# No bfloat16 copy of the expert weights: the second FFN gathers float32 rows, cast in the gather

### Which function is being tuned?

```python
def _L0_ffn_ref(x, router_w, router_b, w1, b1, w2, b2, sw1, sb1, sw2, sb2):
    # E, K, H = 64, 8, 256 experts; ES, HS = 2, 2048 shared experts
    xf = x.reshape(-1, d_)
    probs = softmax(xf @ router_w + router_b)
    tw, ti = top_k(probs, K)
    tw = tw / sum(tw)
    # for every expert e: acc += cw_e * (silu(xf @ W1 + B1) @ W2 + B2)
    routed, _ = scan(body, zeros_like(xf), (w1, b1, w2, b2, arange(64)))
    shared = sum(vmap(shared_mlp)(sw1, sb1, sw2, sb2))
    return routed + shared

x = L0_attn_hidden_states                       # (8, 2048, 1024) float32
x = x + 0.5 * ffn(layernorm(x))
x = x + attn(layernorm(x))                      # softmax over features, 64 landmarks
x = x + 0.5 * ffn(layernorm(x))                 # the same weights as the first
```

### What was edited?

The 32 casting DMAs of the weights, their semaphore and the DRAM tensor of the bfloat16 copy are gone, and so are the plan items that issue them. The weight gather of the second FFN has the float32 input as its source, with the cast to bfloat16 in the gather, as that of the first FFN has it.

```diff
 def make_plan():
-    casts = [("CAST", i) for i in range(32)]
-    def cast(n):
-        plan.extend(casts[:n])
-        del casts[:n]
...
-        plan.append(("CASTS", f))
-        cast(0 if f == 0 else 16)
...
     def attention():
-        cast(9)
...
         plan.append(("WQ",))
-        cast(7)
         plan.append(("KLE",))
...
-    wbf = nc.dram_tensor("wbf", [E * 128, NDK * H + 2 * D], BF16, kind="Internal").ap()
...
-                elif k == "CASTS":
-                    e.wait_ge(dve_top, 4 * it[1] + 4)
-                elif k == "CAST":
-                    r = it[1] * 256
-                    e.dma_start(out=wbf[r:r + 256, :], in_=w_in[r:r + 256, :]).then_inc(d_cast, 16)
...
                     if j == 0:
                         e.wait_ge(dve_w, f + 1)
                         e.wait_ge(pe_inv, NT * (f + 1))
-                        if f == 1:
-                            e.wait_ge(d_cast, 16 * 32)
                     if j >= NST:
                         e.wait_ge(pe_m2, 2 * (n - NST + 1))
-                    e.indirect_dma_start(out=ws[j % NST], out_offset=None, in_=wbf if f == 1 else w_in,
+                    e.indirect_dma_start(out=ws[j % NST], out_offset=None, in_=w_in,
                                          in_offset=bass.IndirectOffsetOnAxis(ap=widx[:, j:j + 1].bitcast(U32), axis=0),
                                          bounds_check=top_w, oob_is_err=False).then_inc(d_w[j % NST], 16)
```

More of the change, by code:

```diff
@@ L117, in ffn @@
             rest = rest[per:]
-        if f == 1:
-            assert not casts
         plan.extend(("UG", f, j) for j in range(3))
@@ L311, in build_nc @@
     d_sw = [sem(f"d_sw{i}") for i in range(NSW)]
-    d_cast, d_u = sem("d_cast"), [sem(f"d_u{i}") for i in range(3)]
+    d_u = [sem(f"d_u{i}") for i in range(3)]
     d_xg = [sem(f"d_xg{i}") for i in range(3)]
```

### What does the profiler show before the change?

How to read it: one execution, slowest core, us unless ns; L and a number is a source line. 1 busy time by engine, 2 the same in 40 slices (tenths; PEclk the granted TensorE clock), 3 DMA queues, 4 the chain that set the end, 5 groups by cost and what they waited for, 6 DMA issues and landing times.

```text
span 3536.8 us, 52127 instructions; the slowest of 8 cores (3449.6 to 3536.8 us)
## 1 busy us (share of the span) xinstructions
PE 2349.0 (66%) x17734; PEld 1337.9 (38%) x17734; DVE 1362.2 (39%) x1950; ACT 972.1 (27%) x1686; POOL 1193.1 (34%) x1194
## 2 busy tenths in 40 slices
PE   1666677777778776451589357641889888988542
PEld 1332344454445443120234133220555555555210
DVE  3453123232233224667322245430333333333667
ACT  2221233333333332110113132110344444444000
POOL 3001333344344434545000000000444554454665
PEclk9988799898999988776799668885999999999776
DMA  7002999789888997859999727999888887788887
GB/s 182 20 0 33 195 224 221 185 209 217 203 203 211 222 209 201 264 190 251 119 113 116 104 48 96 113 108 175 279 259 291 257 248 245 242 250 281 283 309 275
DMA packets 209096, 676.68 MB, mean 191 GB/s; under 512 B 66219, under 2 KB 66795, under 8 KB 189520
## 3 DMA queue, kind: packets, MB, share of 16 engines
q0 software_dynamic: 144160, 447.23, 61.5%
q1 hardware_dynamic: 64688, 226.11, 16.7%
HBM read 1058.68 MB, written 284.16 MB: 380 GB/s over the span
## 4 chain that ended last, share of the span: by engine, by line
PE 38%; DMA 25%; issue 13%; DVE 10%; another core or an unknown queue 7%; ACT 4%; POOL 1%; DVEq 0%; SPq 0%; ACTq 0%; POOLq 0%
PE p L485 34%; DMA y_dram<-arena 11%; DMA arena<-w,widx 6%; DMA arena<-u_dram,tidx 4%; PE p L499 4%; DVE x_sb L978 2%; DVE arena L969 2%; DMA u_dram<-arena 2%; DMA arena<-y_dram,sidx 2%; DVE st L811 2%; DMA arena<-wbf,widx 1%; ACT uT L713 1%; DVE arena L945 1%; ACT arena L749 1%
## 5 line engine op out<-in xcount | busy, mean ns | idle before, releaser
L485 PE MATMUL p<-arena 128*128 128x128 bf16 (+5 forms) x10392 | 1370.8, 288 | 453.7 <-DMA arena<-w,widx 112.1
L485 PEld LDWEIGHTS p<-arena 128*128 128x128 bf16 (+2 forms) x10392 | 783.4, 102 | 1035.9 <-issue 677.9
L969 DVE COPY arena<-p 128x512 f32<-128x512 f32 x764 | 493.6, 686 | 1086.0 <-DMA y_dram<-arena 624.7
L499 PE MATMUL p<-cbf_sb,arena 128*128 128x128 bf16 x3440 | 301.2, 238 | 449.7 <-DVE arena L837 266.0
L485 PE MATMUL p<-uT,arena 128*128 128x512 bf16 x2048 | 521.3, 407 | 92.3 <-ACT arena L734 66.3
L436 POOL DMA_INDIRECT arena<-u_dram,tidx x382 | 383.6, 1004 | 462.9 <-PE p L499 306.6
L749 ACT ACTIVATE arena<-p,b1sel 128x128 bf16<-128x128 f32 x764 | 238.9, 363 | 990.6 <-PE p L485 795.1
L741 ACT COPY arena<-p 128x1024 bf16<-128x1024 bf16 x382 | 386.5, 1012 | 182.8 <-PE p L499 176.7
L499 PEld LDWEIGHTS p<-cbf_sb,arena 128*128 128x128 bf16 x3440 | 240.4, 107 | 468.4 <-issue 468.1
L460 POOL DMA_INDIRECT arena<-y_dram,sidx x256 | 321.3, 1255 | 251.4 <-DVE x_sb L978 135.9
L960 DVE SCALAR_TENSOR_TENSOR x_sb<-p,x_sb 128x512 f32<-128x512 f32 x256 | 175.9, 689 | 515.0 <-PE p L485 461.5
(11 more groups left out here) (104 smaller groups left out, 727.5 us busy)
## 6 DMA issues: line engine op xcount, KB each, us to landing
y_dram<-arena SPq DMA_DIRECT2D x382, 512.0 KB
wbf<-w POOLq DMA_DIRECT2D x32, 2048.0 KB, 135.5
arena<-sw POOLq DMA_DIRECT2D x128, 256.0 KB
x_sb<-x SPq DMA_DIRECT2D x4, 2048.0 KB, 20.7
u_dram<-arena SPq DMA_DIRECT2D x32, 256.0 KB, 2.6
out<-x_sb SPq DMA_DIRECT2D x16, 512.0 KB
arena<-u_dram,tidx POOLq DMA_INDIRECT x382
arena<-y_dram,sidx POOLq DMA_INDIRECT x256
```

The costliest lines, as they stand in the source:

```text
L485: return e.matmul(out=out, lhsT=lhsT, rhs=rhs, start=start, stop=stop, skip_group_check=True)
L499: ins = e.transpose(out=dst[:, dk * 128:dk * 128 + 128], in_=src[:, dk * n:dk * n + n], identity=idn)
L969: e.tensor_copy(out=yt[n % 2][:, dc * 512:dc * 512 + 512], in_=p01[:, dc * 512:dc * 512 + 512]).then_inc(dve_y, 1)
```

### How fast was the old version?

| | before |
|---|---|
| time, median of 3 | 3568.62 us (3523.07 to 3617.32) |
| span of the profiled execution, slowest core (core 1) | 3536.8 us |
| spans of the 8 cores | 3449.6 to 3536.8 us |
| PE busy | 2349.0 us (66%) |
| DVE, ACT, POOL busy | 1362.2, 972.1, 1193.1 us |
| DMA moved by core 1 | 676.68 MB, mean 191 GB/s |
| chain that ended last, largest shares | PE 38%, DMA 25%, issue 13%, DVE 10% |

### What did the forecast say?

The second expert loop was taken as bound by DMA with float32 weights: 214 - 101 - 42 = +71 us on 3568.6 us makes 3640 us, taken as 3636 for small savings in the attention, range 3585 to 3690 us.

### Did it help?

The edit cost 1.4% of the run time.

The changed kernel is slower by 1.4%: the ratio of its time to that of the kernel before is 1.0144, with a 95% interval of 1.0086 to 1.0202. On the 3568.6 us of the kernel before that is 31 to 72 us, in the middle 51. The bare medians, 3576.0 us after and 3592.97 us before, stand the other way round, since they also hold slow runs, such as the one of 3661.93 us after the change, in which four cores had a granted clock of 0.78 to 0.79 and the others 0.86 to 0.87, and the ratio leaves slow runs out. The profiled execution took 3560.28 us, with a span of 3558.7 us on core 2, the slowest.

What follows compares the result with a forecast made beforehand.

Steps and rivals of the forecast that it cites:

- The main cause: Second expert loop: with float32 weights it is bound by DMA and becomes as long as the first, 1029 instead of 815 us.
- What is given back: Start of the second loop and attention: time regained without the casts, 101 and 42 us, together 143 us.
- the wait for the casts: Start of the second expert loop: first gathers stand behind the casts, so it begins 100.7 us after routing; this goes.
- the stalled store: Attention: one store of u_dram takes 43.5 us while casts run, a few us without them; some 42 us regained.
- the loop and its wait: Second expert loop: +214 us of length, all on the path, and 101 us regained at its start.
- The way to the other side: Second expert loop: cores spread out run float32 in 930 us, so the kernel takes about 3540 us; no separate chance given.

### Why was the prediction right?

The forecast was slower by a little, with a time of 3636 us on a kernel before of 3568.6 us, a ratio of 1.019; measured was 1.0144 (1.0086 to 1.0202). The stated range of 3585 to 3690 us is 1.005 to 1.034 as a ratio and holds the measured one; the bare median after, 3576.0 us, lies 9 us below it. Step by step:

- **The main cause: the second expert loop reads its weights as float32 and is bound by its DMA traffic.** The forecast took the first loop, which has always gathered float32, as the model of the second. That held: after the change the two take 1044 and 1037 us on the slowest core, with the same DMA share (0.87), the same 207 GB/s and a granted clock of 0.88 and 0.89. With this source put in alone, all casts and their wait kept, the loop took 1014 to 1060 us against 831 to 890 before, and the kernel 4.7% more (ratio 1.0466, 1.0348 to 1.0584). Without casts and with bfloat16 rows the loop took 818 to 833 us.
- **The lower clock is not what makes the loop long.** In the trace before, cores 6 and 7 had a granted clock of 0.80 in the first loop, which reads float32, and took 1027 and 1032 us for it; cores 0 to 3, at 0.89 to 0.90, took 1022 to 1035 us. The loop from bfloat16 rows does go by the clock, as it is close to PE's own time: 890 and 878 us on cores 4 and 5 at 0.82, 831 to 856 us on the others at 0.94 to 0.96.
- **Why the four-byte source and not casting as such.** With float16 rows, half the bytes of float32 but still cast to bfloat16 in the gather, the loop took 838 us in the median of the cores (822 to 854), and with bfloat16 rows 824 us (818 to 833). That it is the bytes read, and not a dearer cast from four bytes to two, is argued from this and not shown. The Trainium skill, page "DMA: Bandwidth & Descriptors", section "SWDGE vs HWDGE vs iDMA", says that a DMA that casts must be issued by GpSimd; in these kernels all weight gathers are, with and without a cast, and the trace shows 0.99 us of GpSimd for each in either case.
- **Why "bound by the traffic" and not by one late gather.** With the result stores of the second loop cut to an eighth and the float32 gathers kept, the loop fell from 1013 us (median of the cores) to 845 to 873 us, and PE's wait at the weight tiles from 163.7 to 51.2 us. PE's wait for VectorE's copies, which need a free result buffer, fell from 53.6 to 48.1 us only. The stores are issued by SyncE and the gathers by GpSimd, so the traffic of two issuers shares something. The same page of the Trainium skill, section "Issuing engines are not separate DMA queues", says that DMAs of all issuers interleave on the same 16 DMA engines; this run agrees, though a limit in the memory would show the same.
- **What is given back was named rightly, and its sizes were near.** The forecast had the wait for the casts at 100.7 us of the chain and the stalled store at 42 us. From the first token gather to the first weight gather, which waited for the last cast, the time fell from 80 to 4 us (medians of the cores), and the last part of the attention from 200 to 159 us. That the first gathers stand behind the casts is seen at the token gathers, which do not wait for the casts in the program: PE still waited 100.8 us for the first one on the slowest core. Removing the casts with bfloat16 rows in the loop made the kernel 4.5% faster (ratio 0.9554, 0.9494 to 0.9614).
- **The mis-sized terms are the loop and its wait.** The loop was put at +214 us, from stretches of one core whose ends were set at different points: the first stretch began with the wait for the first gathers, the second after it. Between the same marks, first weight gather to first combining gather, that core took 1026 us for the first loop and 834 for the second, so 193 of the 214 us; in the medians of the cores it was 841 before and 1013 after, +171 us unrounded. The wait was put at 101 us for the same reason and is 76 us between the marks. The two errors have one source and offset each other in part: 214 - 101 = 113 us where the marks give some 96. With 41 and 4 us given back in the attention the marks make +51 us, where the forecast had +71; the ratio says +51 us (31 to 72). From cores 0 to 3 alone the marks make +62 us, so the agreement is no better than some 10 us.
- **The way to the other side** was that the cores stretch the float32 loop by running it in step. With the casts kept they entered it over a span of 122 us (2350 to 2472), and it took no less than 1014 us on any core. Without casts they entered the bfloat16 loop over 62 us (2243 to 2305), and it took no more than 833 us.

Three things stay open. The casts cost some 22 us more than the stages that were marked add up to (1 to 43 by the interval). No run gathers float32 rows without a cast. And no run here tells whether the shared limit of the loop is the core's own 16 DMA engines, busy to a share of 0.87, or the memory behind them. The Trainium skill, page "HBM Reference", section "Specifications (TRN2)", says that the two cores of a pair share the bandwidth of one HBM domain. No run here shows it: one with a core of each pair idle in the loop was not tried.

### What carries over to other kernels?

A narrower copy of weights that is made on the device can pay if the stage that reads it is bound by DMA. Here the copy saves some 170 us in the loop, and the casts cost some 120 us in three other stages, 159 us by the ratio, although they ran in large part where the DMA engines have a share of 0.06 to 0.13 without them. Most of the cost is the wait of the first gathers for the last casts and one small store caught behind the casts; so before such a copy is dropped, or made, those two are to be looked at by themselves. Taking out only the explicit wait for the casts was not tried; the token gathers, which have no such wait, were late too. When a kernel has a twin of the stage that changes, its line in the profile is a good forecast, if both are measured between the same two marks.

### What was not expected of the hardware?

- A casting gather from float16 rows is nearly as fast in the loop as a plain one from bfloat16 rows: 838 and 824 us in the median of the cores, 256 and 257 GB/s on core 5, against 1013 us and 207 GB/s from float32 rows.
- The second routing lasts 209 us with the DMA engines at a share of 1.00 and 209 us at 0.06: the casts cost nothing there. What they hurt in the attention is mainly a single store. The 256 KB stores of u_dram landed in 2.0 us (median; at most 12.0) after the change, and took up to 51.2 us before it.
- PE's granted clock in the loop was lowest where PE waited most for weights: 0.89 after the change at 163.7 us, 0.95 with the small stores at 51.2 us, 0.96 before at 8.7 us, and 0.95 with bfloat16 rows and no casts at 2.4 us. PE was busy 719 to 727 us in the short forms of the loop and 766 us in the long one, for the same work.
- The first loop, which is bound by DMA, does not go by that clock: at 0.80 on cores 6 and 7 the first loop took 1027 and 1032 us with PE busy 845 and 848 us, at 0.90 on core 0 it took 1022 us with PE busy 776 us.
